# Graph attention in two layers: layer 1's first loads moved into layer 0, its first maxima as two chains, a one-column maximum on GpSimd

## The edit

Three things. W, a and the first 512 rows of x1 are loaded by SyncE in layer 0's last chunk, into w_ext and into the tile that held layer 0's Wq, Wk and Wv. The 16 maxima of the first batch's first half are done as two independent chains of 512 columns with a semaphore each. GpSimd reduces a tile of one column over the partitions ahead of its wait for those maxima.

```diff
@@ layer0, sync @@
                 load_rows(b, c)
+                if c == NC - 1 and not more:
+                    sp.wait_ge(s_prj, use_number(b, LAST_Q, more) + 1)
+                    ahead(sp)
@@ layer1 @@
-        x_in = sb("x_in", [P, 2, T, F])
+        x_in = [w_qkv[:, 0:2, :, :].rearrange("p a k f -> p (a k) f"), sb("x_in", [P, T, F])]
-        a1_r = low[:, 0:F]
-        a2_r = low[:, F:2 * F]
+        a1_r = w_qkv[:, 2, 0, :]
+        a2_r = w_qkv[:, 2, 1, :]
@@ layer1, sync @@
-            sp.dma_start(w_ext[:, :, 3:F + 3], W.rearrange("(k p) o -> p k o", p=P)).then_inc(s_w, 16)
-            for r, i in ((a1_r, 0), (a2_r, 1)):
-                sp.dma_start(r[:, :], a.rearrange("(s o) one -> s (o one)", s=2)[i].partition_broadcast(P))\
-                  .then_inc(s_w, 16)
...
             def prologue():
-                for g in range(2):
-                    load_piece((0, 0), g)
+                load_piece((0, 0), 1)
@@ layer1, gpsimd, prologue @@
                 pool.tensor_tensor(inv_norm[:, :], norm2[:, :], minus_half[:, 0:1], ALU.pow).then_inc(s_inv, 1)
+                pool.partition_all_reduce(pool_trash[:, :], one[:, :], P, bass.bass_isa.ReduceOp.max)
+                pool.wait_ge(s_first, JB)
                 reduce((0, 0), 0)
@@ layer1, vector @@
+            def first_maxima(j):
+                dve.wait_ge(s_prepread, taken(j))
+                for i, (s_done, least) in enumerate(((s_first, j), (s_best[0], j))):
+                    at = slice(i * CW, (i + 1) * CW)
+                    if j == 0:
+                        dve.tensor_scalar(best[:, 0, at], edges[:, j, at], wh[:, 0, 0, 2:3], None, ALU.min)\
+                           .then_inc(s_done, 1)
+                    else:
+                        dve.wait_ge(s_done, least)
+                        dve.scalar_tensor_tensor(out=best[:, 0, at], in0=edges[:, j, at], scalar=wh[:, 0, j, 2:3],
+                                                 in1=best[:, 0, at], op0=ALU.min, op1=ALU.max).then_inc(s_done, 1)
...
                 for j in range(JB):
-                    maximum((0, 0), 0, j)
+                    first_maxima(j)
@@ build @@
+        def ahead(sp):
+            sp.dma_start(w_ext[:, :, 3:F + 3], W.rearrange("(k p) o -> p k o", p=P)).then_inc(s_w1, 16)
+            for i in range(2):
+                sp.dma_start(w_qkv[:, 2, i, :], a.rearrange("(s o) one -> s (o one)", s=2)[i].partition_broadcast(P))\
+                  .then_inc(s_w1, 16)
+            sp.dma_start(w_qkv[:, 0:2, :, :].rearrange("p a k f -> p (a k) f"),
+                         x1[0, 0:CW, :].rearrange("(t p) f -> p t f", p=P)).then_inc(s_x0, 16)
```

More of the change, by code:

```diff
@@ L33, with layer0 @@
 SEG = 256
-def layer0(nc, x, xT, adjT, wqT, wkT, wvT, woT, bq, bk, bv, bo, gamma, beta, clip_hi, x1):
+def layer0(nc, x, xT, adjT, wqT, wkT, wvT, woT, bq, bk, bv, bo, gamma, beta, clip_hi, w_qkv, ahead, x1):
     B, N, F = x.shape
@@ L128, in layer0 @@
         res = sb("res", [P, 2, T, F])
-        wq = sb("wq", [P, KB, F])
-        wk = sb("wk", [P, KB, F])
-        wv = sb("wv", [P, KB, F])
+        wq = w_qkv[:, 2, :, :]
+        wk = w_qkv[:, 0, :, :]
+        wv = w_qkv[:, 1, :, :]
         wo = sb("wo", [P, KB, F])
@@ L927, in _, with layer1 @@
             run(dve, prologue, chunk, tail)
-def layer1(nc, x1, edges, W, a, s_d, rows_d, out):
+def layer1(nc, x1, edges, w_qkv, w_ext, loaded, s_d, rows_d, out):
     B, N, F = x1.shape
@@ L1041, in layer1 @@
         e_low = sb("e_low", [P, LRING, CW])
-        w_ext = sb("w_ext", [P, KB, F + 3])
         ones = sb("ones1", [P, P])
@@ L1061, in layer1 @@
         pool_tick = sb("pool_tick", [P, 1])
+        pool_trash = sb("pool_trash", [P, 1])
         var_eps = sb("var_eps1", [P, T])
@@ L1068, in layer1 @@
         out_ps = ctx.enter_context(nc.psum_tensor("out_ps", [P, OUT_BANKS, CW], F32))
-        s_w = sem("b_weights_loaded")
+        s_w, s_x0 = loaded
         s_begun = sem("b_transfers_begun")
@@ L1084, in layer1 @@
         s_all = sem("best_reduced")
+        s_first = sem("first_quarter_updated")
         s_rows = sem("rows_made")
@@ L1115, in _ @@
         def _(sp):
-            sp.dma_start(w_ext[:, :, 3:F + 3], W.rearrange("(k p) o -> p k o", p=P)).then_inc(s_w, 16)
-            for r, i in ((a1_r, 0), (a2_r, 1)):
-                sp.dma_start(r[:, :], a.rearrange("(s o) one -> s (o one)", s=2)[i].partition_broadcast(P))\
-                  .then_inc(s_w, 16)
             def load_piece(b, g):
-                sp.dma_start(x_in[:, g % 2, :, :], of_batch(x1, b)[g * CW:(g + 1) * CW, :]
+                sp.dma_start(x_in[g % 2][:, :, :], of_batch(x1, b)[g * CW:(g + 1) * CW, :]
                              .rearrange("(t p) f -> p t f", p=P)).then_inc(s_x[g % 2], 16)
@@ L1363, in _, with prepare @@
             pe.sem_inc(s_mm, ERING)
+            pe.sem_inc(s_x[0], 16)
             pe.wait_ge(s_id, 7)
             first_product = prep.index(("w", 0))
-            def prepare(b, u):
+            def prepare(b, u, first=False):
                 pe.wait_ge(s_prepread, count(b, USES, u + 1))
@@ L1371, in prepare @@
                     kind, g, k = prep[u]
-                    if k == 0:
+                    if k == 0 and g == 0 and first:
+                        pe.wait_ge(s_x0, 16)
+                    elif k == 0:
                         pe.wait_ge(s_x[g % 2], count(b, 32, 16 * (g // 2 + 1)))
@@ L1375, in prepare @@
                         last = pe.transpose(prep_ps[:, u % 2, t * P:(t + 1) * P],
-                                            x_in[:, g % 2, t, k * P:(k + 1) * P], ident[:, :])
+                                            x_in[g % 2][:, t, k * P:(k + 1) * P], ident[:, :])
                 else:
@@ L1392, in prologue @@
                         pe.wait_ge(s_wa, 2 * KB + 1)
-                    prepare((0, 0), u)
+                    prepare((0, 0), u, True)
             order = [(j, (0, 1)) for j in range(LATE)] + [(j, (2, 3)) for j in range(LATE)] \
@@ L1585, in build @@
     x1 = nc.dram_tensor("x1", tuple(x.shape), F32, kind="Internal").ap()
[L1586 to L1595, removed]
+    B, N, F = x.shape
+    KB = F // P
+    with ExitStack() as ctx:
+        edges = ctx.enter_context(nc.sbuf_tensor("edges", [P, N // P, N], I8))
+        w_qkv = ctx.enter_context(nc.sbuf_tensor("w_qkv", [P, 3, KB, F], F32))
+        w_ext = ctx.enter_context(nc.sbuf_tensor("w_ext", [P, KB, F + 3], F32))
+        s_w1 = ctx.enter_context(nc.semaphore("layer1_weights_loaded"))
+        s_x0 = ctx.enter_context(nc.semaphore("x1_first_piece_loaded"))
+        def ahead(sp):
[5 more added lines that the diff above has]
+                         x1[0, 0:CW, :].rearrange("(t p) f -> p t f", p=P)).then_inc(s_x0, 16)
+        layer0(nc, x, xT, adjT, wqT, wkT, wvT, woT, bq, bk, bv, bo, gamma, beta, edges, w_qkv, ahead, x1)
+        s_d = nc.dram_tensor("s_own", (1, N), F32, kind="Internal").ap()
+        rows_d = nc.dram_tensor("rows", (2, 2, N // 2), F32, kind="Internal").ap()
+        layer1(nc, x1, edges, w_qkv, w_ext, (s_w1, s_x0), s_d, rows_d, out)
 def kernel(x, adj, L0_gnn_Wq, L0_gnn_bq, L0_gnn_Wk, L0_gnn_bk, L0_gnn_Wv, L0_gnn_bv, L0_gnn_Wo, L0_gnn_bo,
```

## The computation

```python
Wh = h @ W                                   # 256 -> 256
s_i, s_j = Wh @ a1, Wh @ a2
e = leaky_relu(s_i[:, :, None] + s_j[:, None, :], 0.2)
e = where(adj > 0 or diagonal, e, -inf)
x = layernorm(h + elu(softmax(e, -1) @ Wh))
```

## Where the time went without the edit

| what | value |
|---|---|
| median of three runs | 3761.14 us (3759.18 to 3761.43) |
| profiled execution: own time, span | 3766.52 us, 3764.7 us |
| busy share of the span: PE, DVE, ACT, POOL | 94%, 82%, 68%, 57% |
| layer 1's first DMA issue (W) | 2635.71 us |
| W, `low<-in_a`, `x_in<-x`: issue to landing, median | 2.7, 4.0, 4.8 us |
| `s_own<-wh`, `s_c<-s_own`, `m_c<-highest`: the same | 13.4, 2.1, 2.0 us |
| first exponential of layer 1 | 2697.79 us |
| granted TensorE clock, 2643 to 2652 us / 2652 to 2656 / 2656 to 2668 | 0.50 / 0.95 / 1.00 |

### Profiler output for the unedited kernel

The page is one execution under the profiler, slowest core; times in us unless marked ns, Lnnn a source line. Parts: engine busy times, 40 slices in busy tenths (PEclk is TensorE's granted clock), DMA queues, the critical chain, the costliest instruction groups (busy, mean ns, idle before and its releaser), DMA issues. The chain is left out here.

```text
span 3764.7 us, 136320 instructions
## 1 busy us (share of the span) xinstructions
PE 3554.9 (94%) x57302; PEld 2472.4 (66%) x57302; DVE 3096.7 (82%) x3575; ACT 2547.5 (68%) x3746; POOL 2129.9 (57%) x1088
## 2 busy tenths in 40 slices
PE   5999999999999999999999999997499999999997
PEld 2656655655675575566567556553478888888886
DVE  6787788688688778868877886897599999999996
ACT  2666666666666666656666666664478889898897
POOL 1786778687677767767877776786012111112220
PEclk9999999999999999999999999998699999999999
DMA  6010010001001000100100100000212122222211
GB/s 228 3 36 14 20 37 14 17 17 42 14 14 37 20 14 16 41 14 14 42 14 14 42 14 14 20 19 19 73 47 67 58 70 67 69 68 68 57 34 57
DMA packets 128582, 145.63 MB, mean 39 GB/s; under 512 B 29776, under 2 KB 113616, under 8 KB 125904
## 3 DMA queue, kind: packets, MB, share of 16 engines
q1 hardware_dynamic: 126704, 136.14, 11.3%
q10 hardware_dynamic: 1248, 0.40, 0.1%
HBM read 102.70 MB, written 33.75 MB: 36 GB/s over the span
## 5 line engine op out<-in xcount | busy, mean ns | idle before, releaser
L275 POOL TENSOR_TENSOR psums<-probs 128x1024 f32<-128x1024 f32 x512 | 1288.4, 2517 | 631.8 <-ACT probs L378 630.2
L378 ACT ACTIVATE probs<-probs 128x1024 f32<-128x1024 f32 x1024 | 1083.7, 1058 | 818.3 <-DVE probs L854 796.9
L490 PE MATMUL ctx_ps<-probs,v_rows 64*32 64x512 f32 x16256 | 1479.5, 590 | 11.7 <-DVE seg_ctx L777 10.4
L854 DVE SCALAR_TENSOR_TENSOR probs<-sc_ps,edges 128x1024 f32<-128x1024 f32 x1024 | 1225.4, 1217 | 217.2 <-PE sc_ps L477 205.9
L477 PE MATMUL sc_ps<-q_cols,k_cols 64*32 64x512 f32 x16384 | 1207.0, 592 | 48.3 <-DVE probs L854 44.9
L1413 PE MATMUL out_ps<-wh,e 128*128 128x257 f32 x4096 | 926.0, 382 | 51.8 <-DVE e L1540 51.0
L1413 PEld LDWEIGHTS out_ps<-wh,e 128*128 128x128 f32 x4096 | 772.4, 190 | 170.9 <-issue 39.1
L490 PEld LDWEIGHTS ctx_ps<-probs,v_rows 64*32 64x32 f32 x16256 | 660.7, 106 | 291.8 <-issue 189.8
L477 PEld LDWEIGHTS sc_ps<-q_cols,k_cols 64*32 64x32 f32 x16384 | 531.0, 106 | 341.5 <-issue 217.2
L484 PE MATMUL den_ps<-psums,ones 64*32 64x512 f32 x4064 | 599.6, 594 | 18.0 <-DVE seg_ctx L777 11.2
L286 POOL TENSOR_TENSOR ctx_t<-ctx_t,seg_ctx 128x1024 f32<-128x1024 f32 x224 | 535.7, 2392 | 49.5 <-DVE seg_ctx L777 49.4
(11 more groups left out here) (96 smaller groups left out, 3216.4 us busy)
## 6 DMA issues: line engine op xcount, KB each, us to landing
x_cols<-in_xT SPq DMA_DIRECT2D x8, 2048.0 KB, 7.9
probs<-in_adjT SPq DMA_DIRECT2D x16, 1024.0 KB, 8.3
x_rows<-in_x SPq DMA_DIRECT2D x32, 512.0 KB, 4.1
x<-res SPq DMA_DIRECT2D x32, 512.0 KB, 2.9
x_in<-x SPq DMA_DIRECT2D x32, 512.0 KB, 4.8
x_res<-x SPq DMA_DIRECT2D x32, 512.0 KB, 5.8
out<-h SPq DMA_DIRECT2D x32, 512.0 KB, 3.3
high<-rows SPq DMA_DIRECT2D x16, 512.0 KB, 4.2
```

Source lines behind the costliest of these rows:

```text
L275: pool.tensor_tensor(psums[:, q % 2, pair, :], probs[:, (SJ * q) % RING, pair, :], probs[:, (SJ * q + 1) % RING, pair, :], ALU.add).then_i ...
L378: act.activation(probs[:, n % RING, pair, :], probs[:, n % RING, pair, :], ACT.Exp, scale=DH ** -0.5).then_inc(s_exp, 1)
L490: return pe.matmul(ctx_ps[quad(h), z, :], v_rows[head_rows(r), n % JB, at:at + QUAD], probs[head_rows(r), n % RING, h, :], start=start, st ...
L854: dve.scalar_tensor_tensor(out=probs[:, n % RING, pair, :], in0=sc_ps[:, p, :, :], scalar=-LIM, in1=clip_hi[:, j, c * CW:(c + 1) * CW][:, ...
```

## On the chip

Change in run time: -0.17%.

The changed kernel takes 3754.91 us, median of 22 runs, against 3760.95 us before (22 runs): ratio 0.9983, 95% interval 0.9976 to 0.999. That is 6.0 us, or 0.16%: faster beyond the interval, but by less than 0.2%. One of the changed kernel's runs was slow, 4696.45 us at a granted clock of 0.748; the ratio is over the other 21, whose median is 3754.84 us.

What follows compares the result with a forecast made beforehand. The prediction took the hand-over from layer 0 to layer 1 to be bound by latency, with all later work waiting for it. Loads 4.3, maxima 2.2 and GpSimd 4.8 sum to 11.3 us saved, giving 3750 us, range 3746.5 to 3755.

Steps and rivals of the forecast that it cites:

- Its other case: If the 10.82 us idle before GpSimd's first reduction is no first-use cost, 6.5 us are left: 3754.6 us, within 0.2%.
- Loads, 4.3 us: At layer 1's start, early loads let half the transposes run early; they end near 2642.4 us instead of 2646.8, gaining 4.3.
- Maxima, 2.2 us: VectorE's twelve dependent steps of 1.38 us each become about 1.20 with two independent 512-column operations, gaining 2.2 us.
- GpSimd, 4.8 us: Before GpSimd's first reduction, the one-column call pays a 4.8 us first-use cost (10.82 against 6.04) while VectorE still works.
- The second path, the floor: Own terms' store and read-back move only 4.3 us, landing at 2677.5; maxima land near 2678.5, so the floor just clears.
- The way to slower: Early loads and moved buffers disturb layer 0's attention steps: 0.3% more is 8 us, ending near 3769 us; chance slower 0.03.

## Afterwards

### Why the prediction's sum was too large

The measured gain, 6.0 us, is that of the early loads: with them alone the kernel was 6.5 us faster than the kernel before on the same chip, and its hand-over (from layer 1's first transfer to its first exponential) took 56.4 us, against 56.6 us for the whole change and 62.1 us before. Nothing of the two other parts shows at the end. GpSimd's wait ahead of the first reduction stayed at 10.32 us, against 10.82 before, because the own terms' store was open beside it and an addition on GpSimd undid the one-column call. The prediction said 3750 us from 4.3 us for the loads, 2.2 for the maxima as two chains and 4.8 for GpSimd, 11.3 in all, with a range up to 3755. The time, 3754.91, lies 0.1 us inside that edge, and within 0.2% of the kernel before where "faster by over 0.2%" had been given 0.77. That it fell inside the range is luck, as only one of the three terms came. Its other case, 3754.6 us if the GpSimd term fails, is close to the measured time for a wrong reason in part: it still counted 2.2 us for the maxima, and the loads gave more than their 4.3.

**Loads, 4.3 us: right in mechanism, a little small.** The first product starts 5.14 us earlier (7.37 us from layer 1's start against 12.51), since piece 1, the second 512 rows, landed in 4.0 us where 4.8 was taken. Against that, more of the first products ran at the lower level of TensorE's clock (0.50 of full speed, 1.2 GHz). The changed kernel was granted 0.50 from 2636.20 to 2640.00 us and 0.67 on average in the 2.3 us behind, so the lower level held up to about 5 us after the first product's start; TensorE had stood idle for 0.85 us in the transposes just before. The kernel before was at 0.90 on average from 3.8 us on. So the first sixteen matmuls took 6.33 us instead of 5.81, and the own terms (s_i of each node) were stored 4.59 us earlier.

**Maxima, 2.2 us: a failed size.** The prediction priced a step of two independent maxima at 1.20 us. Its "Two independent operations of 512 columns take 1.29" came from plain additions of f32. One maximum of 512 int8 columns takes 0.746 us, and they start every 0.666 us, so a step costs 1.33 us and not 1.20, against 1.38 for one dependent operation. Twelve steps gained 0.57 us. Even this did not reach the end: with one chain the gap between the maxima and the reduction was 9.89 us, with two 10.32.

**GpSimd, 4.8 us: the failed step.** The prediction read the difference between 10.82 us ahead of the first reduction and 6.04 ahead of a later one as "the cost of first use, which the one-column call pays". It is not a first use, and the call does not pay it. A first use costs what all uses cost: with the own terms' store held back and no one-column call the gap was 5.83 us. What made it 10 us is that store, 2048 values of 4 bytes, issued but not yet landed while GpSimd got ready; with the store held back and nothing else changed the gap was 5.98 us (one trace of each). And the call could not pay ahead for the later reduction, as a plain addition of one column stands on GpSimd between them, and behind it the reduction is made ready anew: the trace of the changed kernel has a MODIFY_POOL_CONFIG of GpSimd's sequencer at 2661.87 us, between the addition and the reduction, and that of the kernel without the addition has none there. Without that one addition the reduction started at once when the last maximum was done, and the kernel took 3751.38 us, ratio 0.9969, against 0.9983 for the change as it was made. The hand-over fell from 56.6 to 51.4 us. How much of that the one-column call has a part in is open, as no run left out both the call and the addition.

The Trainium skill, page "GPSIMD Engine Reference", section "Architecture", says that the first call to a freshly loaded GpSimd kernel pays for loading its code, about 6 us, with no instruction visible in the profile. The traces agree in size where that store is not open: 5.83 to 6.23 us, and 6.00 us ahead of the one-column call even with rows being loaded at 86 GB/s beside it. Here these 6 us return at every change from a plain operation to the reduction, and 9.9 to 10.8 us were measured with the store open.

**The second path, the floor: seen, but taken for separate.** The prediction had the own terms land at 2677.5 and the maxima at 2678.5 us, and called that clear. The own terms did come first, but their store also held up the other path. In the three kernels that had the addition and stored the own terms as soon as they were made (the one before, the changed one, the one with the early loads alone) the reduction began 3.9 to 4.8 us after that store had landed. Counted along that store, the gain of 5.49 us in the hand-over is 4.59 from the earlier issue, 0.49 as the store itself was shorter, 0.52 as the gap after its landing was, less 0.11 from the reduction to the first exponential. That the landing sets the reduction's start is argued, not shown: in all three the maxima also ended 6.3 to 6.4 us ahead of the landing, so these traces cannot tell the two apart.

How the store holds GpSimd up is open. The Trainium skill, page "DMA: Bandwidth & Descriptors", section "Issuing engines are not separate DMA queues", says that transfers started by the scalar, sync and gpsimd engines run on the same 16 DMA engines. No run here shows a meeting there. In the kernel before, the packets of the store all start between 2668.69 and 2669.96 us, before the addition at 2673.39, and from 2670.1 to 2679.6 us the trace shows 0 GB/s (stretch, us, busy time of each engine, clock, DMA share, GB/s):

```profile
2668.50:2670.10 1.60, 0.00 (x0) 0.00 (x0) 1.50 (x2) 0.00 (x0) 0.00 (x0) 0.80 0.60 5
2670.10:2679.60 9.50, 0.00 (x0) 0.00 (x0) 3.08 (x4) 0.00 (x0) 0.19 (x1) 0.50 0.00 0
```

So the store is open until its landing at 2679.63 us without moving anything that is recorded. Nor does any packet of the kind "instruction" lie in the stretched gaps. What the runs show is that the gap is 6 us without the open store and 10 with it. Why it ends about 4 us after the landing and not at it was not tried. Nor is it known why the store took 11.4 to 13.4 us from kernel to kernel.

**The way to slower** (the early loads disturb layer 0's last steps) did not come: layer 1 began at 2628.91 to 2635.53 us in the five kernels with those loads, against 2635.71 in the one profile before.

### What to carry to other kernels

Before pricing a gap without a visible cause as a cost of first use, look at what is open beside it in that one place: an odd gap on one engine may belong to another engine's transfer that has been issued and has not landed. To prepare an engine early helps only if nothing after it undoes the preparation, so look at every instruction between the early call and the one that counts. And when two paths meet within a microsecond, test whether they share something before calling one of them clear.

### What the runs showed of the hardware

- GpSimd's reduction over the partitions has about 6 us (5.7 to 6.5 in the six traces) of unseen preparation after a plain GpSimd operation, each time again. In the one place where it followed another reduction there was none: it started when VectorE's last maximum was done.
- A store of 2048 separate values of 4 bytes, open for 11.4 to 11.9 us, went with a preparation of 9.9 to 10.8 us in three kernels, though it moves 8 KB; held back, it left 5.98 and 5.83 us.
- A masked maximum of 512 int8 columns takes 0.746 us, and two in a row start 0.666 us apart; of 1024 columns 1.29, in a dependent chain 1.38. To halve it and run two chains gains 0.05 us a step.
